# Moving seven ScalarE weight casts between the softmax units of a fused adaLN, attention and expert layer

## The chip, the cores and the metric

The kernel runs on the 8 cores of one Trainium2 chip. The sequence has 1024 tokens; each core computes 128 of them, so each core reads all of x, all weights, and writes 128 rows of 256. No core talks to another. The metric is the device time of the slowest core, in microseconds (us). The time before is 99.18 us, the median of 3 runs (98.97 to 99.31).

## What is computed

One transformer block with adaptive layer norm, all in float32, cut to what matters here:

```python
h = layernorm(x) * (1 + ca) + sa
x = x + ga * attn(h)             # 16 query heads of 16, 4 key/value heads: 4 head groups of 4 heads
h = layernorm(x) * (1 + cb) + sb
logits = h @ router.T + rb       # top 2 of 8 experts, softmax of the two
gate_up = h @ gate_up_proj[e] + b            # per expert 256 -> 2 * 256
act = (clip(up) + 1) * min(gate, 7) * sigmoid(1.702 * gate)
x = x + gb * sum_e score[e] * (act @ down_proj[e] + bd[e])
```

## The kernel before

The work of a core is one straight program per engine, tied by semaphores; the order on each engine is written out by hand. Every engine works its list in order.

**Attention.** After layer norm and the projections, the four head groups are worked as five units: the tuples (0, 0) and (0, 1) are the two halves of the first group (two heads each, so 256 columns), and (1, 1), (2, 1), (3, 1) are the other three groups (512 columns). A unit goes through eight key tiles kt: TensorE multiplies keys and queries (`unit_scores`, L956, into three PSUM banks in turn), ScalarE takes the exponential (`exponentials`, L475), TensorE multiplies by the values (`values`, L971). Ahead of a unit its row maxima are needed: TensorE makes the scores once more for each head and half (`half_scores`, L924), VectorE reduces each to a maximum (`half_max`, L668), splits the four maxima of a group (`split_shift`, the last step L707), TensorE transposes the result (`shift_rows`, L943) and ScalarE copies it (`shifted_queries`, L466). The dictionary `BETWEEN` says, for each unit and key tile, which of these other steps TensorE does between two score matmuls. After a group ScalarE copies its output (`attention_out`, L483), TensorE transposes it (`head_rows`, L981), VectorE sums and normalises it (`normalise_heads`, L677, L679, L681), TensorE transposes again (`attention_rows`, L987), VectorE copies (`attention_columns`, L687) and TensorE projects (`project_out`, L1000).

**Gate/up weights.** The second stage multiplies in a two-part format: a high part and the rest. Each of the 8 experts has 2 blocks, 16 parts in all, numbered i = 0 to 15, each 128x512. The high part is a cast: `gu_high_part(i)` on ScalarE (L489) for i below `GU_HIGH_ACT` = 8, on VectorE (L692) for i from 8 to 15, where `HIGH_AT_DVE` puts two after the last maxima, three after `normalise_heads(1)` and three after `normalise_heads(2)` with its `attention_columns(0)`. The low part is a subtraction on GpSimd (POOL), `gu_low_part(i)` (L368), which waits for cast i.

**ScalarE's order.** Part 0 is cast ahead of the first exponential. `HIGH_AT` says after which exponential, as (unit, part, kt), each of parts 1 to 7 is cast. The list is read inside ScalarE's loop over units and key tiles, right behind the exponential and ahead of a copy that belongs to the same kt.

**POOL's order** from there on: low parts 0 to `GU_HIGH_FIRST` - 1 = 3; then the chain of the gates (L376, L379, L381, L384), the gating of the output projection (L389), the biased input (L391, L393, read by TensorE's `residual`, L994); then low parts 4 to 15; and last `inverse_deviation(PAIRS, ...)`, the power that gives the reciprocal deviation of the second layer norm (L325). This last one waits for VectorE's variance (L571), and VectorE's normalisation (L575) waits for it, and behind that the whole expert stage (L1065 to L1137 on TensorE, then the output L817, L820).

**SP's queue** issues all loads. The one that hangs on this order is the second half of the down weights (L304), which overwrites `gu_first`, the source of parts 0 to 3, and waits until POOL has done four low parts; its first reader is expert 4's down projection.

Of the kernel before, what the change touches and what calls it, by code (L numbers as in the profile page):

```python
# [63 lines left out]

GU_HIGH_FIRST = 4
GU_HIGH_ACT = 8
HIGH_AT = {(0, 0, 0): (1,), (0, 0, 4): (2,), (0, 0, 7): (3,), (0, 1, 1): (4,), (0, 1, 4): (5,),
           (0, 1, 5): (6,), (1, 1, 0): (7,)}
EXPERT_BUFS = 4

HIGH_AT_DVE = ((8, 9), (10, 11, 12), (13, 14, 15))
# [7 lines left out]
def adaln_block(nc, first, x, wmod_a, wmod_b, wqkv, rows, wout, rwt, bgu, bdown, wgu, wdown, out):  # L79

    with ExitStack() as ctx:
# [319 lines left out]
        def _(act):  # L401
# [83 lines left out]
            def gu_high_part(i):  # L485

                e, c = divmod(i, C)
                act.wait_ge(gu_in[e // 2], 16)
                nc.scalar.copy(gu_high[:, e, c, :], w_gu[e // 2][:, e % 2, c, :]).then_inc(gu_hi, 1)  # L489
# [3 lines left out]
            for (u, part), unit in BETWEEN.items():  # L493
                for kt in range(KT):
                    exponentials(u, kt, part)
                    if (u, part, kt) == (0, 1, 1):
                        act.wait_ge(gates_full, 2 * C)
                        nc.scalar.copy(gates_raw[:, :, :], ps[:, 6, :].rearrange("p (b d) -> p b d", b=2)).then_inc(gates_evac, 1)
                    for i in HIGH_AT.get((u, part, kt), ()):
                        gu_high_part(i)  # L500
# [693 lines left out]
```

## Time and profile before

| | before |
|---|---|
| median of 3 runs | 99.18 us (98.97 to 99.31) |
| the profiled execution | 98.94 us |
| span of its slowest core (core 2), which all rows below are from | 97.2 us |
| spans of the eight cores | 94.3 to 97.2 us |
| TensorE busy in the span | 82.9 us |
| VectorE, ScalarE, POOL busy | 62.9, 48.6, 42.8 us |

The time of an execution is 1.7 us above the span of its slowest core. All times below are in us from the start of the span. The attention units fill about 32 to 64 us, the output projection and second layer norm 64 to 72 us, the experts 72 to 94 us. Consecutive instructions of one engine overlap at their ends in the record, so the distance between starts of two neighbours is shorter than a duration: a cast of ScalarE lasts 0.61 to 0.69 us, but the next instruction starts 0.51 us after it.

### The profile page before, as it was taken

What the parts mean: (1) busy time and instruction counts of PE and PEld (TensorE: products, weight loads), DVE (VectorE), ACT (ScalarE), POOL (GpSimd) and SP (SyncE); (2) the same over time, 40 slices, a digit from 0 to 9 for tenths busy, and PEclk for the clock granted to TensorE, in tenths of its full rate; (3) what the DMA queues carried; (4) which work ended last, traced back from release to release, by engine and by line L of the source; (5) the groups of instructions that cost most, each with busy time, mean ns of one, the idle gap of its engine ahead of it and who ended that gap; (6) DMA issues with size and microseconds to landing.
All of it is one profiled execution on the core that took longest, in us unless ns stands there. A gap on an engine that the chain in (4) does not pass through costs nothing.

```text
span 97.2 us, 1621 instructions; the slowest of 8 cores (94.3 to 97.2 us)
## 1 busy us (share of the span) xinstructions
PE 82.9 (85%) x525; PEld 63.4 (65%) x525; DVE 62.9 (65%) x170; ACT 48.6 (50%) x108; POOL 42.8 (44%) x46
## 2 busy tenths in 40 slices
PE   0670399999997999999999999994999999999970
PEld 0660499797985988555644546462898878688850
DVE  0243635799989889879998374787469494446221
ACT  5000401545467889989676989620132643328310
POOL 7320320699200478999999869596200000000000
PEclk9999999999999999999999999999999999999999
DMA  2699999964997800697000000000000000000001
GB/s 51 110 79 240 376 200 296 350 258 118 354 320 199 331 3 3 236 341 293 0 0 0 0 7 0 0 3 0 0 7 0 0 0 0 3 0 0 0 0 54
DMA packets 2648, 10.28 MB, mean 106 GB/s; under 512 B 440, under 2 KB 704, under 8 KB 1744
## 3 DMA queue, kind: packets, MB, share of 16 engines
q1 hardware_dynamic: 2640, 10.18, 34.0%
q8 instruction: 4, 0.07, 0.3%
q14 instruction: 4, 0.03, 0.1%
HBM read 10.05 MB, written 0.13 MB: 105 GB/s over the span
## 4 chain that ended last, share of the span: by engine, by line
PE 67%; DVE 11%; DMA 9%; ACT 7%; issue 2%; SPq 1%; DVEq 0%
PE ps L956 9%; DMA w_mod_a<-in_wmod_a 9%; PE ps L971 9%; PE ps L1119 7%; PE ps L924 5%; PE ps L827 4%; PE ps L1096 4%; PE ps L1097 4%; PE ps L1101 4%; PE ps L867 3%; PE ps L857 3%; DVE neg_half L668 3%; PE ps L833 2%; PE ps L981 2%; ACT probs L475 2%; DVE qx L654 2%
## 5 line engine op out<-in xcount | busy, mean ns | idle before, releaser
L668 DVE TENSOR_REDUCE neg_half<-ps 128x1 f32<-128x512 f32 x32 | 20.4, 684 | 2.4 <-PE ps L924 2.2
L475 ACT ACTIVATE probs<-ps 128x512 f32<-128x512 f32 (+1 forms) x40 | 19.2, 521 | 3.4 <-PE ps L956 3.0
L956 PE MATMUL ps<-queries,keys 128*128 128x512 f32 (+1 forms) x40 | 15.3, 417 | 0.2 <-ACT probs L475 0.2
L368 POOL TENSOR_TENSOR queries<-early,gu_high 128x512 fp32r<-128x512 f32 x8 | 10.8, 1372 | 2.4 <-DVE gu_high L692 2.4
L924 PE MATMUL ps<-keys,queries 128*128 128x512 f32 x32 | 11.5, 421 | 0.3 <-ACT queries L438 0.3
L833 PE MATMUL ps<-first_sb 128*128 128x128 f32 x48 | 8.4, 333 | 3.3 <-DMA first_sb<-in_first 3.3
L956 PEld LDWEIGHTS ps<-queries,keys 128*128 128x128 f32 x40 | 7.3, 188 | 6.0 <-issue 2.5
L325 POOL TENSOR_TENSOR rstd<-var_eps,minus_half 128x2 f32<-128x2 f32 (+1 forms) x5 | 3.7, 735 | 14.9 <-DVE var_eps L571 14.9
L833 PEld LDWEIGHTS ps<-first_sb 128*128 128x128 f32 x48 | 7.8, 244 | 3.4 <-DMA first_sb<-in_first 3.3
L971 PE MATMUL ps<-probs,v_op 128*32 128x256 f32 x128 | 9.6, 389 | 0.0
L368 POOL TENSOR_TENSOR gu_low_own<-gu_first,gu_high 128x512 fp32r<-128x512 f32 x4 | 5.1, 1283 | 9.0 <-ACT gu_high L489 9.0
L827 PE MATMUL ps<-silu_rep,w_mod_a 128*128 128x1 f32 x16 | 3.5, 351 | 4.5 <-DMA w_mod_a<-in_wmod_a 4.5
L539 ACT COPY probs<-ps 128x256 f32<-128x256 f32 x8 | 3.0, 372 | 7.8 <-PE ps L1110 7.7
L793 DVE SCALAR_TENSOR_TENSOR probs<-probs,ps 128x256 f32<-128x256 f32 x8 | 3.3, 417 | 5.4 <-ACT probs L532 5.4
L827 PEld LDWEIGHTS ps<-silu_rep,w_mod_a 128*128 128x128 f32 x16 | 3.5, 330 | 4.8 <-issue 4.8
L411 ACT ACTIVATE early<-x_sb,minus_mean,rstd 128x256 f32<-128x256 f32 x4 | 2.4, 599 | 8.2 <-DVE minus_mean L588 8.2
L924 PEld LDWEIGHTS ps<-keys,queries 128*128 128x128 f32 x32 | 5.8, 188 | 1.0 <-issue 0.5
L1096 PE MATMUL ps<-gu_high,keys 128*128 128x512 f32 x16 | 6.4, 401 | 0.0
L692 DVE CAST gu_high<-early 128x512 fp32r<-128x512 f32 x8 | 5.5, 736 | 0.0
L564 DVE BATCH_NORM_STATS2 stats<-x_sb 128x6 f32<-128x256 f32 x8 | 3.0, 417 | 3.8 <-DMA x_sb<-in_x 3.8
L971 PEld LDWEIGHTS ps<-probs,v_op 128*32 128x32 f32 x128 | 2.8, 108 | 4.0 <-ACT probs L475 2.1
L867 PEld LDWEIGHTS ps<-w_qkv,early 128*128 128x128 f32 x32 | 4.5, 224 | 1.1 <-ACT early L418 0.6
(141 smaller groups left out, 175.3 us busy)
## 6 DMA issues: line engine op xcount, KB each, us to landing
early<-in_wgu SPq DMA_DIRECT2D x3, 1024.0 KB, 5.8
x_sb<-in_x SPq DMA_DIRECT2D x4, 256.0 KB, 8.1
w_mod_b<-in_wmod_b SPq DMA_DIRECT2D x1, 1024.0 KB, 11.1
gu_first<-in_wgu SPq DMA_DIRECT2D x1, 1024.0 KB, 13.1
w_mod_b<-in_wdown SPq DMA_DIRECT2D x1, 1024.0 KB, 5.9
gu_first<-in_wdown SPq DMA_DIRECT2D x1, 1024.0 KB, 7.3
w_mod_a<-in_wmod_a SPq DMA_DIRECT2D x1, 512.0 KB, 9.0
w_qkv<-in_wqkv SPq DMA_DIRECT2D x1, 384.0 KB, 8.0
```

The lines of the kernel that those rows point to most:

```text
L368: nc.gpsimd.tensor_tensor(gu_low[e][:, c, :], w_gu[e // 2][:, e % 2, c, :], gu_high[:, e, c, :].bitcast(F32), ALU.subtract).then_inc(gu_lo, 1)
L475: nc.scalar.activation(probs[:, quad % PROB_BUFS, kt % 4, cols], ps[:, MAX_BANKS + n % SCORE_BANKS, cols], ACT.Exp, scale=1.0 / HD).then_i ...
L668: nc.vector.tensor_reduce(neg_half[:, n, half:half + 1], ps[:, at % MAX_BANKS, :], AXIS_X, ALU.max, negate=True).then_inc(max_done, 1)
L692: nc.vector.tensor_copy(gu_high[:, e, c, :], w_gu[e // 2][:, e % 2, c, :]).then_inc(gu_hi_dve, 1)
L827: last = nc.tensor.matmul(col, w[:, c, at:at + P], silu_rep[:, c, 0:1], start=(c == 0), stop=(c == C - 1))
L833: nc.tensor.matmul(ps[:, bank, 0:P], ident, ident, start=True, stop=True)
L867: last = nc.tensor.matmul(ps[:, 4 + half, at:at + 2 * KV], hT[:, c, t * P:(t + 1) * P], w_qkv[:, c, D:QKV], start=(c == 0), stop=(c == C - 1))
L924: nc.tensor.matmul(ps[:, at % MAX_BANKS, :], q_max[:, g, i, :], k_op[:, g // 2, half * BLK:(half + 1) * BLK], start=True, stop=True).then_ ...
L956: nc.tensor.matmul(ps[:, MAX_BANKS + n % SCORE_BANKS, cols], k_op[:, u // 2, kt * P:(kt + 1) * P], q_exp[:, u, heads, :].rearrange("p i t ...
L971: last = nc.tensor.matmul(ps[j * VW:(j + 1) * VW, 6, cols], v_op[:, 4 * part + j, u, :], probs[:, quad % PROB_BUFS, j, cols], start=(part ...
L1096: nc.tensor.matmul(ps[:, bank, :], h2_high[:, c, :], gu_high[:, e, c, :], start=False, stop=False)
L1119: last = nc.tensor.matmul(ps[:, 0, 0:D], actT[:, e % 2, c, :], w_down(e)[:, c, :], start=False, stop=(e == EXPERTS - 1 and c == IC - 1))
```

## The change

Only the dictionary `HIGH_AT` changes. Parts are cast in the same order; the places move.

```diff
-HIGH_AT = {(0, 0, 0): (1,), (0, 0, 4): (2,), (0, 0, 7): (3,), (0, 1, 1): (4,), (0, 1, 4): (5,),
-           (0, 1, 5): (6,), (1, 1, 0): (7,)}
+HIGH_AT = {(0, 0, 0): (1,), (0, 1, 5): (2,), (1, 1, 0): (3,), (1, 1, 2): (4,), (1, 1, 4): (5,),
+           (1, 1, 6): (6,), (2, 1, 0): (7,)}
```

| part | cast before, behind the exponential of | cast after, behind the exponential of |
|---|---|---|
| 1 | (0, 0), kt 0 | (0, 0), kt 0 |
| 2 | (0, 0), kt 4 | (0, 1), kt 5 |
| 3 | (0, 0), kt 7 | (1, 1), kt 0 |
| 4 | (0, 1), kt 1 | (1, 1), kt 2 |
| 5 | (0, 1), kt 4 | (1, 1), kt 4 |
| 6 | (0, 1), kt 5 | (1, 1), kt 6 |
| 7 | (1, 1), kt 0 | (2, 1), kt 0 |

No instruction is added or taken away, and the order on VectorE, POOL, TensorE and SP is as before.

## Rows read from the trace of the kernel before

**Rows 1.** The chain that ended last: start, length, engine and line.
```profile
35.58 0.51 ACT gu_high L489
...
37.21 0.51 ACT gu_high L489
...
38.75 0.52 ACT gu_high L489
...
65.85 1.29 DVE attn L681
```
**Rows 2.** Timeline of TensorE: start, length, line, tiles, count, idle before.
```profile
38.94 0.47 PE L924 MATMUL ps<-keys,queries 128*128 128x512 f32 x1
39.61 0.38 PE L956 MATMUL ps<-queries,keys 128*128 128x256 f32 x1 [0.21 <-ACT probs L475]
40.71 0.60 PE L943 MATMUL ps<-first_sb,qx 128*128 128x128 f32 x4
46.52 0.60 PE L943 MATMUL ps<-first_sb,qx 128*128 128x128 f32 x4
67.28 0.30 PE L987 MATMUL ps<-first_sb,attn 128*128 128x128 f32 x1 [1.26 <-DVE attn L681]
```
**Rows 3.** Timeline of ScalarE, same columns, first and second head group.
```profile
37.10 0.62 ACT L489 CAST gu_high<-gu_first 128x512 fp32r<-128x512 f32 x1
37.60 0.67 ACT L475 ACTIVATE probs<-ps 128x256 f32<-128x256 f32 x2
...
42.93 0.60 ACT L475 ACTIVATE probs<-ps 128x512 f32<-128x512 f32 x1 [0.43 <-PE ps L956]
43.42 0.61 ACT L489 CAST gu_high<-early 128x512 fp32r<-128x512 f32 x1
43.93 1.57 ACT L475 ACTIVATE probs<-ps 128x512 f32<-128x512 f32 x3
...
47.15 0.59 ACT L466 CAST queries<-ps 128x512 fp32r<-128x512 f32 x1 [0.45 <-PE ps L943]
...
48.72 0.60 ACT L475 ACTIVATE probs<-ps 128x512 f32<-128x512 f32 x1 [0.48 <-PE ps L956]
49.72 1.29 ACT L475 ACTIVATE probs<-ps 128x512 f32<-128x512 f32 x2 [0.41 <-PE ps L956]
51.42 1.29 ACT L475 ACTIVATE probs<-ps 128x512 f32<-128x512 f32 x2 [0.40 <-PE ps L956]
```
**Rows 4.** Timeline of POOL, same columns, from low part 3 to the end.
```profile
37.80 1.28 POOL L368 TENSOR_TENSOR gu_low_own<-gu_first,gu_high 128x512 fp32r<-128x512 f32 x1 [0.34 <-ACT gu_high L489]
39.04 1.94 POOL L376 TENSOR_SCALAR w_mod_a<-gates_raw 128x512 f32<-128x512 f32 x1
...
48.70 2.52 POOL L368 TENSOR_TENSOR gu_low_own<-early,gu_high 128x512 fp32r<-128x512 f32 x2
51.18 2.57 POOL L368 TENSOR_TENSOR queries<-early,gu_high 128x512 fp32r<-128x512 f32 x2
54.12 2.71 POOL L368 TENSOR_TENSOR queries<-early,gu_high 128x512 fp32r<-128x512 f32 x2 [0.37 <-DVE gu_high L692]
57.78 4.15 POOL L368 TENSOR_TENSOR queries<-early,gu_high 128x512 fp32r<-128x512 f32 x3 [0.96 <-DVE gu_high L692]
63.01 1.41 POOL L368 TENSOR_TENSOR queries<-early,gu_high 128x512 fp32r<-128x512 f32 x1 [1.07 <-DVE gu_high L692]
64.37 2.67 POOL L368 TENSOR_TENSOR keys<-early,gu_high 128x512 fp32r<-128x512 f32 x2
69.61 0.57 POOL L325 TENSOR_TENSOR rstd<-var_eps,minus_half 128x1 f32<-128x1 f32 x1 [2.57 <-DVE var_eps L571]
```
**Rows 5.** Timeline of VectorE, same columns.
```profile
39.69 0.17 DVE L707 TENSOR_REDUCE qx<-max_parts 128x4 f32<-128x8 f32 x1
...
57.62 0.42 DVE L692 CAST gu_high<-early 128x512 fp32r<-128x512 f32 x1
57.96 1.54 DVE L692 CAST gu_high<-early 128x512 fp32r<-128x512 f32 x1
...
65.85 1.28 DVE L681 TENSOR_TENSOR attn<-summed,rden 128x64 f32<-128x64 f32 x1
```
**Rows 6.** Timeline of POOL in narrow windows: single low parts beside VectorE's casts.
```profile
59.18 1.48 POOL L368 TENSOR_TENSOR queries<-early,gu_high 128x512 fp32r<-128x512 f32 x1
60.63 1.30 POOL L368 TENSOR_TENSOR queries<-early,gu_high 128x512 fp32r<-128x512 f32 x1
```
**Rows 7.** The page's slices: TensorE's granted clock, in tenths, 40 slices.
```profile
PEclk9999999999999999999999999999999999999999
```

## The prediction

> **What bounds the kernel now.** I read the chain that ended last first, then the timelines of the engines where it changes hands. In the first head group the chain lies on ScalarE, and three of its links there are the casts that the change moves, about 0.51 us each [rows 1]. In the second group and up to 62 us it lies on TensorE. From 64 to 69 us it is a relay between engines, with one link that is out of proportion: VectorE's small multiplication L681, 1.28 us [rows 1, 5] where its size deserves far less. It starts at 65.85, in the middle of POOL's last low part (the pair that starts at 64.37 and lasts 2.67, so ends at 67.04), and ends 0.09 us behind it [rows 4, 5]. So an operation of VectorE on SBUF waits for POOL's running one. The same is seen on the cast at 57.96: 1.54 us against 0.42 for its neighbour, while POOL's part that began at 57.78 ran until 59.18 [rows 4 to 6]. After 69 us the chain needs the reciprocal deviation, POOL's very last instruction, at 69.61. POOL had been idle for 2.57 us before it [rows 4]. That idle time, and the smaller ones before it, are what the change draws on.
>
> **First group: what is taken off ScalarE.** Four casts leave the stretch from 35.5 to 40.5 us: parts 2 and 3, and parts 4 and 5; the one behind (0, 1), kt 5 stays as a place. That is 4 x 0.51 = 2.0 us of ScalarE. The path gets less. What comes next on TensorE is `shift_rows` at 40.71, and its input, VectorE's L707, is done at 39.69 + 0.17 = 39.86 [rows 2, 5], on a run of maxima that no cast touches. So at most 40.71 - 40.0 = 0.7 us. Nearly all of it is to be had: TensorE's L924 at 38.94 waits for those maxima and stays, but the score matmul at 39.61 waited for a ScalarE exponential [rows 2] that now comes earlier, and moves to about 39.2; the values step behind it had waited for one too. I take 0.65 us, within 0 and 0.7.
>
> **Second group: what is put on ScalarE.** The exponential of (1, 1), kt 0 waited for TensorE at 42.93 [rows 3], so it moves with it, to 42.28. From there to the copy L466, which started at 47.15, ScalarE now has five exponentials, the copy of the output and three casts: 6 x 0.48 + 3 x 0.51 = 4.4 us, so the copy starts at about 46.7. TensorE has its input ready at 46.52 + 0.60 = 47.12 [rows 2], less 0.65 = 46.47. So the third cast (part 5), which stands right before this copy, sticks out by 0.2 us, and the gain left is 47.15 - 46.7 = 0.45 us. The casts of parts 6 and 7 stand where exponentials are 1.00 us apart (48.72 to 49.72; the second of the pair at 49.72 starts at 50.42, and the next at 51.42) with 0.40 and 0.41 us of idle time [rows 3]: 0.48 + 0.51 = 0.99 fits, at no cost. If that cover were gone, each would cost its 0.51. The bounds for the whole of ScalarE's part are thus a gain of 0.7 us and a gain of 0 (the casts of parts 6 and 7 sticking out by 0.2 us each as well); I carry 0.45, as TensorE's own work fills the chain from there to 62 us.
>
> **POOL: what waits for the moved casts.** This is the large term. POOL's low part 3 stands ahead of the gates chain, which stands ahead of low parts 4 to 15, which stand ahead of the reciprocal deviation. Part 3 was cast at 37.10 [rows 3] and is now cast at 42.28 + 0.49 = 42.77: 5.67 us later. Everything on POOL behind it moves: low part 4 from 48.70 to 54.37. (POOL's wait for part 2 is hidden in this.) The cast parts 4 to 7 are all there by 51 us, and VectorE's parts 8 and 9 by 54, so POOL doesn't wait again. Its idle time behind 48.70 was 0.37 + 0.96 + 1.07 + 2.57 = 4.97 us [rows 4]. The delay is larger by 5.67 - 4.97 = 0.70 us. So with its operations as long as they are now, POOL alone puts the reciprocal deviation 0.70 us later.
>
> They will not be as long as now. Undisturbed, two low parts take 2.48 us from 48.70 to 51.18, 1.24 each, and 12 would take 14.9. The 12 took 67.04 - 48.70 - 2.40 of idle = 15.94, so 1.06 us are collisions: parts that ran beside a VectorE cast are 1.36 to 1.45 us from start to start (57.78 to 59.18 is 1.40, 59.18 to 60.63 is 1.45) [rows 4, 6], 0.15 us each. Before, half of VectorE's 8 casts fell in POOL's idle gaps. After, POOL has no gaps between 54.4 and its end, so each cast and each L681 meets it: 8 casts and 2 or 3 multiplications, 10 x 0.15 = 1.5 us, 0.4 more than now (casts 8 and 9 hit the gates chain and push part 4 to about 54.5). Bounds: 0 more, and 0.7 more if each costs 0.2. POOL's end is then 54.4 + 14.9 + 1.5 = 70.8, against a need at 69.61: the step is 1.1 us late.
>
> **VectorE: what waits for POOL.** The same collisions, seen from the other side. Each cast of VectorE waits for POOL's running part and is let in at its end, as at 57.96 [rows 5]. With POOL busy throughout I take it that a part is let in behind each cast, so they alternate. Counting from L681 of group 1 at about 56.6, let in at the end of part 5 (57.0): casts 10, 11 and 12 at the ends of parts 6, 7 and 8; L681 of group 2 at the end of part 9; casts 13, 14 and 15 at the ends of 10, 11 and 12; and L681 of group 3, which is on the path, at the end of part 13. That is ten parts from 54.5, 10 x 1.24 + 8 x 0.15 = 13.6, so 68.1; it ended at 67.13 before [rows 5]. This line is 1.0 to 1.1 us late too. The two meet at the reciprocal deviation and don't add. TensorE's `attention_rows(0)` and its values matmuls are held some 0.5 us by casts 10 to 12, which takes the gain of 0.45 back at 62 us; nothing is lost on top of it, since the last group's output then comes at the old time and waits for VectorE. The gain on ScalarE thus reaches the end only as the 0.65 by which part 3 is not even later.
>
> The Trainium skill, SBUF — State Buffer, section "SBUF: two separate sides", says that VectorE and GpSimd share one pair of ports as an exclusive lock, held for the whole instruction by whichever started first, the other being fully blocked. By that, VectorE's waits are as long as I take them. Its section "A bandwidth-pool intuition that's wrong (but worth ruling out)" has the blocked side start about 115 ns behind VectorE's end, which by that page would cost POOL a whole cast each time and not 0.15 us; the rows here disagree, and rival 3 has what it would come to.
>
> **Other queues.** SP's load of the second down weights waits for four low parts: 5.7 us later, from 39.1 to 44.8, some 7 us to land, and expert 4 needs it after 85 us: nothing. The gated output weights and biased input on POOL end at 54.4 in place of 48.7, and are first read at 59.7 by `residual`: nothing, 5 us of cover. L681 of group 0 may wait up to 1.3 us more for the longer gates operations; VectorE's idle time of 0.4 to 0.5 us before the maxima of head 15 takes most of it.
>
> **The sum.** Profiled execution 98.94 us, plus 1.1 us at the reciprocal deviation, everything behind it unchanged: 100.0. The median of the runs stands 0.24 above this execution, so I predict 99.18 + 1.1 = 100.3 us.
>
> **The rivals.** (1) POOL is not late: a gain. If VectorE's casts cost POOL nothing, part 15 ends at 54.4 + 14.9 = 69.3, near the new need of 69.61 - 0.45 = 69.16, and the time is 98.94 - 0.3, on the median 98.9, down to 98.7 if L681 also meets POOL at a better moment than now (1.05 of its 1.28 us was waiting). The point from which it decides: collisions of under 0.3 us in all, where the rows show 1.06 already. For it speaks only that POOL's records are rough. 6 in 100. (2) The casts in the second group cost ScalarE all that the first group gave: then part 3 is later by 0.45 to 0.65 more, POOL ends at 71.3, and the time is 99.18 + 1.6 = 100.8. For it speaks that three of the engine's idle times there are only 0.4 to 0.5 us; against it that each cast has one of its own. 13 in 100. (3) A cast shuts POOL out for its whole 0.42 us: 10 x 0.42 = 4.2 of collisions in place of 1.5, so 2.7 us more, 103.0. Against it the part at 59.18, 0.20 us longer than a free one although a cast was let in as it began. 4 in 100. (4) VectorE loses one more turn to POOL ahead of the last L681, for instance if L681 of group 1 is not let in ahead of part 6: one part of 1.4 us more, 101.7. 10 in 100. (5) TensorE's clock: its idle time of 1.26 us at 67.28 [rows 2] becomes about 2.4 us; should the granted clock fall to 1.2 GHz, the expert stage would pay microseconds. On this core it stayed at 2.4 GHz, its upper level, through the 1.26 us [rows 7]. 3 in 100.
>
> **How the numbers follow.** The forecast (between 0.7 and 1.4 us slower: 99.8 to 100.7) has 60 in 100. The range is 99.5 to 101.4: it reaches below 99.8 for collisions no more frequent than now and a part 4 somewhat earlier, and up through rival 2, and leaves out rivals 1, 3, 4 and 5 for the most part. Of this kernel a measurement can tell about 0.3% (0.3 us) from no change. Faster by more than that: 5 in 100, most of rival 1. Within it: 7 in 100, the rest of rival 1 and a little of cases between. Slower: 88 in 100.
>
> **What would show it right or wrong.** In the changed kernel: no cast on the chain between 35 and 40 us and `shift_rows` at about 40.1; ScalarE's L466 of the second group at 46.7; low part 3 starting near 43.5 and low part 4 near 54.4; POOL without gaps from there; the casts L692 of VectorE mostly 1.3 to 1.8 us long; the last L681 ending near 68.2; POOL's L325 starting near 70.7 with next to no idle time before it. The prediction is wrong if POOL's parts stay at 1.24 us from start to start, or if L325 starts before 69.8.

## The result, and the profile after

| | before | after |
|---|---|---|
| median of four runs | 99.25 us (98.97, 99.18, 99.31 and 108.62) | 101.48 us (101.31 to 101.76) |
| ratio of the runs | | 1.029, 95% interval 1.0255 to 1.0326 |
| profiled execution | 98.94 us | 101.59 us |
| span of its slowest core | 97.2 us (core 2) | 99.8 us (core 4) |
| VectorE, ScalarE, POOL busy | 62.9, 48.6, 42.8 us | 67.2, 48.6, 43.2 us |

The change makes the kernel 2.2 us slower by the medians and 2.9% slower by the recorded ratio (the runs in the table alone give 2.2 to 2.4%; the profiled executions are 2.65 us apart). In some executions the cores of one die run at a lower granted clock and the time is some per cent longer, as in the run of 108.62 us; the ratios, and the ranges given below for runs of changed kernels, leave such executions out where they matter. I had forecast 100.3 us and a range up to 101.4: the direction held, the size and the range did not.

The two slowest cores began the attention at different moments (0.4 us apart, from the loads), so I compare stretches and not clock times. The scale step of the second layer norm on VectorE, L721, stands ahead of every cast that the change moves; it starts at 33.84 before (core 2) and at 33.45 after (core 4). From it I count to the end of the last L681, to the start of POOL's L325, from there to the start of the modulation L744 on VectorE, and from that to the end. Medians of the eight cores of one profiled execution each, in us:

| stretch | before | after |
|---|---|---|
| L721 to the end of the last L681 | 33.28 | 34.69 |
| L721 to L325 | 35.76 | 37.24 |
| L325 to L744 | 1.65 | 2.72 (1.64 to 3.25) |
| L744 to the end | 25.91 | 25.91 |

Within a row the cores agree to 0.1 us before; after, they do so only in the first row and the last. There are thus two losses. The last L681 ends 1.4 us later on all cores, and L325 with it. The other loss differs from core to core: from L721 to L744 it is 37.4 us on every core before; after, it is 38.8 on two cores and 40.1 to 40.5 on the other six, so those six lose another 1.3 to 1.6 us, in part ahead of L325 (which is at 37.17 to 37.27 on five cores and at 37.50 to 37.78 on three). The slowest core pays both, 3.0 us, and began 0.4 us earlier: that is the 2.65 us between the two profiled executions.

**The first loss.** POOL's timeline of the changed kernel, core 4; columns as in [rows 4]:

```profile
43.25 1.29 POOL L368 TENSOR_TENSOR gu_low_own<-gu_first,gu_high 128x512 fp32r<-128x512 f32 x1 [1.84 <-ACT gu_high L489]
44.50 1.94 POOL L376 TENSOR_SCALAR w_mod_a<-gates_raw 128x512 f32<-128x512 f32 x1
...
54.20 2.70 POOL L368 TENSOR_TENSOR gu_low_own<-early,gu_high 128x512 fp32r<-128x512 f32 x2
56.85 11.21 POOL L368 TENSOR_TENSOR queries<-early,gu_high 128x512 fp32r<-128x512 f32 x8
68.03 2.48 POOL L368 TENSOR_TENSOR keys<-early,gu_high 128x512 fp32r<-128x512 f32 x2
70.72 0.57 POOL L325 TENSOR_TENSOR rstd<-var_eps,minus_half 128x1 f32<-128x1 f32 x1 [0.20 <-DVE var_eps L571]
```

The idle times of [rows 4] behind low part 4 (0.37, 0.96, 1.07, 2.57) are gone but for 0.20 us. Twelve low parts run in one piece from 54.20 to 70.51.

VectorE's timeline in narrow windows beside it. Casts 8 and 9 take 0.95 us each beside POOL's gates operations, and each of casts 10 to 15 now waits for a low part and takes 1.34 to 1.55 us, where five of all eight took 0.42 us before, as the one at 57.62 [rows 5]:

```profile
56.54 0.44 DVE L681 TENSOR_TENSOR attn<-summed,rden 128x64 f32<-128x64 f32 x1
56.91 1.55 DVE L692 CAST gu_high<-early 128x512 fp32r<-128x512 f32 x1
58.38 1.52 DVE L692 CAST gu_high<-early 128x512 fp32r<-128x512 f32 x1
59.82 1.54 DVE L692 CAST gu_high<-early 128x512 fp32r<-128x512 f32 x1
61.28 0.43 DVE L677 TENSOR_REDUCE summed<-ps 128x68 f32<-128x272 f32 x1
...
61.96 0.64 DVE L681 TENSOR_TENSOR attn<-summed,rden 128x64 f32<-128x64 f32 x1
...
67.54 0.61 DVE L681 TENSOR_TENSOR attn<-summed,rden 128x64 f32<-128x64 f32 x1
```

The chain that ended last has moved accordingly, from TensorE to these casts (start, length, engine and line; between 42 and 62 us it was on TensorE before, but for one copy of ScalarE):

```profile
58.38 2.98 DVE gu_high L692 x2
61.36 0.36 DVE summed L677
...
62.72 4.22 DVE gu_high L692 x3
66.94 0.36 DVE summed L677
```

**The second loss.** TensorE's timeline at the end of the attention, core 4:

```profile
68.30 0.30 PE L987 MATMUL ps<-first_sb,attn 128*128 128x128 f32 x1 [2.46 <-DVE attn L681]
...
69.33 2.56 PE L1065 MATMUL ps<-b_gu,pick 128*128 128x512 f32 x5
71.69 1.85 PE L833 MATMUL ps<-first_sb 128*128 128x128 f32 x10
73.38 0.38 PE L1073 MATMUL ps<-first_sb,gates_raw 128*128 128x128 f32 x2
```

The idle time before L987 is 2.46 us, against 1.26 before [rows 2]. On core 1 of the same execution, with the same idle time of 2.46 us, the granted clock stayed at its upper level there, and the same two groups take 1.51 and 1.27 us:

```profile
69.30 1.51 PE L1065 MATMUL ps<-b_gu,pick 128*128 128x512 f32 x5
70.65 1.27 PE L833 MATMUL ps<-first_sb 128*128 128x128 f32 x10
71.76 0.38 PE L1073 MATMUL ps<-first_sb,gates_raw 128*128 128x128 f32 x2
```

L325 starts at 70.72 on core 4 and 70.61 on core 1, but L1073 at 73.38 and at 71.76: 2.66 against 1.15 us. The row of the granted clock in the page's slices, of the slowest core, shows one dip where before there was none [rows 7]:

```profile
PEclk9999999999999999999999999999589999999999
```

The 5 and the 8 cover 69.9 to 74.9 us. Six of the eight cores have such a dip to the lower level, 1.2 GHz; they are the six that lose the additional 1.3 to 1.6 us.

### The profile page after: what moved, and what is told of

Same layout as the page of the kernel before. It is cut to its first block, busy times and chain, and to the rows that moved or that the text cites. A ratio compares the mean times of both kernels' runs of the same rounds, so it can differ in the third digit from the quotient of the medians.

```text
span 99.8 us, 1621 instructions; the slowest of 8 cores (97.4 to 99.8 us)
## 1 busy us (share of the span) xinstructions
PE 84.2 (84%) x525; PEld 64.4 (65%) x525; DVE 67.2 (67%) x170; ACT 48.6 (49%) x108; POOL 43.2 (43%) x46
## 4 chain that ended last, share of the span: by engine, by line
PE 54%; DVE 23%; DMA 9%; ACT 6%; issue 3%; SPq 1%; POOL 1%; DVEq 0%
DMA w_mod_a<-in_wmod_a 9%; DVE gu_high L692 7%; PE ps L1119 7%; PE ps L956 6%; PE ps L924 5%; PE ps L827 4%; PE ps L971 4%; PE ps L1097 4%; PE ps L1096 4%; PE ps L1101 4%; DVE neg_half L668 3%; PE ps L1065 3%; PE ps L833 3%; PE ps L857 3%; ACT probs L475 2%
## 5 line engine op out<-in xcount | busy, mean ns | idle before, releaser
L833 PE MATMUL ps<-first_sb 128*128 128x128 f32 x48 | 9.0, 350 | 2.9 <-DMA first_sb<-in_first 2.9
L833 PEld LDWEIGHTS ps<-first_sb 128*128 128x128 f32 x48 | 8.5, 263 | 3.1 <-DMA first_sb<-in_first 2.9
L692 DVE CAST gu_high<-early 128x512 fp32r<-128x512 f32 x8 | 10.5, 1361 | 0.0
L325 POOL TENSOR_TENSOR rstd<-var_eps,minus_half 128x2 f32<-128x2 f32 (+1 forms) x5 | 3.7, 734 | 12.2 <-DVE var_eps L571 12.2
L1096 PE MATMUL ps<-gu_high,keys 128*128 128x512 f32 x16 | 6.4, 401 | 0.0
L1101 PE MATMUL ps<-gu_high,keys 128*128 128x512 f32 x16 | 5.0, 394 | 0.0
```

The source lines that it names most:

```text
L692: nc.vector.tensor_copy(gu_high[:, e, c, :], w_gu[e // 2][:, e % 2, c, :]).then_inc(gu_hi_dve, 1)
L833: nc.tensor.matmul(ps[:, bank, 0:P], ident, ident, start=True, stop=True)
L1096: nc.tensor.matmul(ps[:, bank, :], h2_high[:, c, :], gu_high[:, e, c, :], start=False, stop=False)
L1101: last = nc.tensor.matmul(ps[:, bank, :], h2_low[:, c, :], gu_high[:, e, c, :], start=False, stop=(c == C - 1))
```

## Experiments

The theory: 1.5 us come from POOL, which got its gates chain and low parts 5.9 us later and now collides with VectorE all the way; the rest comes from TensorE's clock, which fell because the idle time in front of L987 doubled. The rivals: the three casts added to ScalarE in the second group cost the time; the fall of the clock costs nothing on the path; POOL's order alone, without the collisions, explains the loss. Medians of runs are compared with the kernel before on the same chip. The stretches are counted as above.

### e1_after_warm: the changed kernel, TensorE kept busy

```diff
             head_rows(G - 1)
-            keep_warm(2, 4)
+            keep_warm(2, 12)
```

> The changed kernel with 12 in place of 4 of the small warming products after the last group's transpose, in the stretch in which TensorE stood idle for 2.46 us. Theory (two costs: 1.1 us from VectorE and POOL waiting for each other, and about 1.2 us because TensorE's granted clock fell to 1.2 GHz after the long idle time on six of eight cores): no fall of the clock there, VectorE's and POOL's rows unchanged, 100.3 us. Rival (the clock in that stretch costs nothing on the path, all of the 2.2 us is the port and POOL's order): 101.4 us, unchanged.

100.34 us (100.04 to 100.45), before 98.65; ratio 1.016 (1.009 to 1.023). TensorE's timeline, core 4:

```profile
64.73 2.84 PE L833 MATMUL ps<-first_sb 128*128 128x128 f32 x24
68.18 0.30 PE L987 MATMUL ps<-first_sb,attn 128*128 128x128 f32 x1 [0.60 <-DVE attn L681]
...
69.22 1.51 PE L1065 MATMUL ps<-b_gu,pick 128*128 128x512 f32 x5
```

L721 to L325 is 37.10 to 37.22 on the eight cores, as in the changed kernel where the clock held; L325 to L744 is 1.64 or 1.65 on all eight. Sixteen more small matmuls, whose products nobody uses, take back the whole second loss and leave the whole first one. The rival without a price for the clock falls. The 100.34 us meet the 100.3 that I expected only because the kernel before was faster in these runs than the 99.18 that I counted from: the loss left is 1.6 us by the ratio, not 1.1.

### e2_before_nowarm: the same idle time, in the kernel before

```diff
             head_rows(G - 1)
-            keep_warm(2, 4)
```

> The kernel before without the four warming products behind the last group's transpose; TensorE's idle time there grows from 1.26 to about 2.3 us, and nothing else changes. Theory (idle time alone makes the clock fall): the clock falls to 1.2 GHz between 67 and 73 us on several cores, the time is 100.2 to 100.5 us. Rival (the fall in the changed kernel came from something else, as the casts): 99.2 us.

100.18 to 101.16 us, before 98.65; ratio 1.020 (1.011 to 1.029), which is 1.9 us. Core 4:

```profile
66.53 0.45 PE L987 MATMUL ps<-first_sb,attn 128*128 128x128 f32 x1 [2.13 <-DVE attn L681]
...
68.02 2.69 PE L1064 MATMUL ps<-b_gu,pick 128*128 128x512 f32 x5
70.52 2.33 PE L833 MATMUL ps<-first_sb 128*128 128x128 f32 x10
```

(L1064 is L1065, one line up.) The end of the last L681 is where it was, 33.27 behind L721. By the median core L325 is 0.58 us later (0 to 0.7), because on six cores the projection ahead of it runs at the lower clock, and L325 to L744 is 2.99. Idle time of 2.1 us alone, with none of the moved casts, brings the fall, on all eight cores in this execution. It costs more than I had expected: 0.58 + 1.34 = 1.9 us by the stretches too. (The profiled execution took 101.79 us, longer than the others; I rest the place of the fall on it, and the amount on the times of the others.)

### e3_after_gates_first: the changed casts, POOL not held by part 3

```diff
-GU_HIGH_FIRST = 4
+GU_HIGH_FIRST = 2
```

(against the changed kernel)

> The changed kernel with GU_HIGH_FIRST 2 in place of 4: POOL does the gates chain ahead of low parts 2 and 3, so it isn't held by the cast of part 3. Theory (the loss starts at POOL's wait for the cast of part 3): POOL regains its slack, low part 4 starts near 51, the last L681 ends as before or earlier, no clock fall; 98.8 to 99.3 us. Rival (the three casts added to ScalarE's second group cost the time): still above 101 us.

98.30 us (98.20 to 98.56), before 98.65; ratio 0.995 (0.992 to 0.998). POOL, core 6:

```profile
38.68 1.94 POOL L376 TENSOR_SCALAR w_mod_a<-gates_raw 128x512 f32<-128x512 f32 x1 [3.40 <-ACT gates_raw L498]
...
59.18 4.13 POOL L368 TENSOR_TENSOR queries<-early,gu_high 128x512 fp32r<-128x512 f32 x3 [0.37 <-DVE gu_high L692]
...
69.05 0.57 POOL L325 TENSOR_TENSOR rstd<-var_eps,minus_half 128x1 f32<-128x1 f32 x1 [1.34 <-DVE var_eps L571]
```

All eight casts of ScalarE stand where the change put them, and both losses are gone: L325 is at 35.27 behind L721 (35.76 before, 37.24 after), with the clock full behind it. The loss hangs on POOL's order, that is on what has to wait behind low part 3, and not on the casts as work of ScalarE. (The time is below the 98.8 to 99.3 us that I expected, again counted from 99.18; against the kernel before of the same runs it is 0.5% less.)

### e4_before_late47: parts 4 to 7 moved, 2 and 3 not

```diff
-HIGH_AT = {(0, 0, 0): (1,), (0, 0, 4): (2,), (0, 0, 7): (3,), (0, 1, 1): (4,), (0, 1, 4): (5,),
-           (0, 1, 5): (6,), (1, 1, 0): (7,)}
+HIGH_AT = {(0, 0, 0): (1,), (0, 0, 4): (2,), (0, 0, 7): (3,), (1, 1, 0): (4,), (1, 1, 2): (5,),
+           (1, 1, 4): (6,), (1, 1, 6): (7,)}
```

> One part of the change alone: parts 2 and 3 cast where they were before, parts 4 to 7 moved to the second group (behind kt 0, 2, 4 and 6 of (1, 1)). POOL's gates chain starts as before, and ScalarE has the same casts in the second group as in the changed kernel. Theory: no loss; TensorE reaches the second group 0.3 to 0.6 us earlier, the last L681 meets POOL at another moment (0 to 1.3 us of wait): 98.3 to 99.5 us. Rival (casts in the second group are what costs): above 101 us.

98.49 us (98.24 to 98.82), before 98.65; ratio 0.998 (0.995 to 1.001). L325 is at 35.54 behind L721, 0.22 us earlier than before. The second group's casts on ScalarE, four of them here, cost nothing, which ends that rival; and the relief of the first group is worth 0.2 us at the end, too little for these runs to tell from none.

### e5_after_no_late_casts: six of VectorE's casts left out

```diff
-                nc.vector.tensor_copy(gu_high[:, e, c, :], w_gu[e // 2][:, e % 2, c, :]).then_inc(gu_hi_dve, 1)
+                dve.wait_ge(gu_zero, 1)
+                if i >= 10:
+                    nc.vector.tensor_reduce(gu_high[:, e, c, 0:1], w_gu[e // 2][:, e % 2, c, 0:4], AXIS_X,
+                                            ALU.max).then_inc(gu_hi_dve, 1)
+                else:
+                    nc.vector.tensor_copy(gu_high[:, e, c, :], w_gu[e // 2][:, e % 2, c, :]).then_inc(gu_hi_dve, 1)
```

(against the changed kernel; not shown: the semaphore `gu_zero` and POOL's early zeroing of these high parts, which updates it)

> The changed kernel without VectorE's casts of parts 10 to 15 (each is replaced by a maximum over 4 elements with one input, and POOL zeroes those high parts once while it is idle early on, so the output is not the reference's). POOL starts low part 4 as late as in the changed kernel. Counted from the scale step of the second layer norm on VectorE (L721), L325 started at 35.77 before and at 37.2 after. Theory (0.3 of the 1.45 us is POOL's order alone, the rest are VectorE's casts and POOL's parts waiting for each other): POOL's parts at 1.24 us, L325 at 36.0 to 36.2, the last L681 ends at 32.0 to 33.3, clock mostly kept, 98.9 to 99.5 us. Rival (POOL's lateness alone makes the loss, the port hardly matters): L325 still at 36.9 or later, above 100 us.

101.21 to 102.52 us, before 99.21; ratio 1.026 (1.018 to 1.033). It is as slow as the changed kernel, by neither mechanism that I had offered. VectorE, core 4 (L682 is L681, moved down by a line):

```profile
56.42 0.46 DVE L682 TENSOR_TENSOR attn<-summed,rden 128x64 f32<-128x64 f32 x1
...
60.98 4.70 DVE L682 TENSOR_TENSOR attn<-summed,rden 128x64 f32<-128x64 f32 x1
```

and POOL:

```profile
56.75 8.84 POOL L368 TENSOR_TENSOR queries<-early,gu_high 128x512 fp32r<-128x512 f32 x7
66.02 1.30 POOL L368 TENSOR_TENSOR queries<-early,gu_high 128x512 fp32r<-128x512 f32 x1 [0.43 <-DVE gu_high L695]
```

The multiplication of group 2 waited from 60.98 until POOL's run ended at 65.59, past the ends of three parts, 4.7 us, on all eight cores (4.67 to 4.72). POOL's parts ran at 1.26 us and stopped only because low part 13 waited for VectorE, which was stuck behind this multiplication. L325 comes 37.73 to 37.78 us behind L721 on four cores. On the other four the clock fell in the long wait (on core 4 from 65.2 to 72.0 us), and it comes at 38.95 to 39.69. The run doesn't split the first loss as it was meant to. It shows that "let in at the end of the running part", on which the prediction rests, isn't a rule.

### e9_after_narrow_casts: the same casts, 64 of 512 columns

```diff
-                nc.vector.tensor_copy(gu_high[:, e, c, :], w_gu[e // 2][:, e % 2, c, :]).then_inc(gu_hi_dve, 1)
+                dve.wait_ge(gu_zero, 1)
+                n = 64 if i >= 10 else 2 * INNER
+                nc.vector.tensor_copy(gu_high[:, e, c, 0:n], w_gu[e // 2][:, e % 2, c, 0:n]).then_inc(gu_hi_dve, 1)
```

(against the changed kernel, with the zeroing of the run before)

> The changed kernel with VectorE's casts of parts 10 to 15 cut to 64 of 512 columns (POOL zeroes those high parts once early on, so the output is not the reference's). They still need the port but hold it for a fraction of the time. In the run without these casts the L681 of group 2 waited 4.7 us, past three ends of POOL's parts. Theory (each cast that is let in behind a part opens POOL's run, and the next operation of VectorE gets in too): the narrow casts and both L681 are let in one per part, L681 under 1.3 us; POOL's parts near 1.3 us from start to start, L325 at 36.5 to 36.9 behind L721. Rival (a multiplication that meets POOL's run in this place is shut out whatever stood before it): L681 of group 2 again at 4 us or more.

100.5 us in its one run, before 98.95. VectorE and POOL, core 7:

```profile
56.95 3.85 DVE L695 CAST gu_high<-early 128x64 fp32r<-128x64 f32 x3
...
61.40 0.70 DVE L682 TENSOR_TENSOR attn<-summed,rden 128x64 f32<-128x64 f32 x1
```

```profile
54.25 2.69 POOL L368 TENSOR_TENSOR gu_low_own<-early,gu_high 128x512 fp32r<-128x512 f32 x2
...
69.59 0.57 POOL L325 TENSOR_TENSOR rstd<-var_eps,minus_half 128x1 f32<-128x1 f32 x1
```

With a narrow cast back in each place, the multiplication of group 2 takes 0.69 to 0.72 us on seven of the eight cores. On core 4 of the same execution it takes 4.42 us, as in the run without the casts:

```profile
60.45 4.42 DVE L682 TENSOR_TENSOR attn<-summed,rden 128x64 f32<-128x64 f32 x1
```

It started there 27.91 us behind L721, between the 27.90 of core 7 and the 27.93 of core 2, where it was let in, and the same three casts stood before it. My theory, that a cast opens POOL's run for what follows, thus held on seven cores and failed on one. L721 starts at 33.50 on core 7, so L325 is at 36.09, as on the other six (36.07 to 36.14): lower than I had expected, 1.15 us less than in the changed kernel and 0.33 more than before. So on these cores 0.3 us of the first loss remain when POOL starts its parts just as late but the casts are narrow; 1.1 to 1.2 us come with the width of the casts, POOL's twelve parts lasting 15.2 us in place of 16.3 beside them and VectorE's own turns being shorter too. The time of the run says less: on core 7, the slowest, the clock fell behind an idle time of 1.80 us, and L325 to L744 is 3.24 there.

### e6_after_part3_at_015: half the lateness

```diff
-HIGH_AT = {(0, 0, 0): (1,), (0, 1, 5): (2,), (1, 1, 0): (3,), (1, 1, 2): (4,), (1, 1, 4): (5,),
+HIGH_AT = {(0, 0, 0): (1,), (0, 1, 1): (2,), (0, 1, 5): (3,), (1, 1, 2): (4,), (1, 1, 4): (5,),
```

> The changed kernel with part 2 cast behind (0, 1), kt 1 and part 3 behind (0, 1), kt 5, so that the cast of part 3 is about 2.3 us later than before and not 5.9. Theory (POOL had 4.97 us of idle time to give, and the loss starts beyond it): POOL's low part 4 is 2.5 us later than before, L325 at 35.2 to 35.8 behind L721, no fall of the clock, 98.2 to 98.9 us. Rival (any lateness of part 3 costs, in proportion): 0.6 us slower than before, 99.3 us.

(against the changed kernel)

99.31 us (98.99 to 99.80), before 99.21; ratio 1.001 (0.998 to 1.004). The time is above my 98.2 to 98.9, and the rival's 0.6 us more than before lies outside the interval too. POOL's low part 4 starts at 52.25 on core 4, 17.96 behind L721 (34.29): 3.1 us later than before (14.86), a bit more than the 2.5 expected. POOL's last idle time is 1.34 us. L325 is at 36.03, 0.27 later than before, outside my bracket, and with the clock full. Half the lateness costs less than a fifth of the first loss: it is not proportional, but the free part is not the whole 4.97 us either, since the collisions begin as soon as the gaps are gone (casts 10 to 12 take 4.46 us here, 2.22 in the kernel before).

### e8_before_casts_early and e7_after_gates_first_casts_early: dealing out VectorE's casts anew

```diff
-HIGH_AT_DVE = ((8, 9), (10, 11, 12), (13, 14, 15))
+HIGH_AT_DVE = ((8, 9, 10, 11), (12, 13, 14), (15,))
```

(against the kernel before; e7 has `((8, 9, 10), (11, 12, 13), (14, 15))` on top of e3)

> The kernel before with VectorE's casts dealt out 4, 3 and 1 in place of 2, 3 and 3. POOL's two idle times of about 1 us in front of parts 10 and 13 are filled, so it ends earlier. Theory (the last L681 waits only for a part that is running): POOL's last part ends near 65.2, L681 takes 0.23 in place of 1.28 us, L325 1.0 us earlier behind L721 (34.8), TensorE's idle time shorter; 97.6 to 98.0 us. Rival (the earlier casts wait for POOL's parts and hold VectorE's sums of groups 1 and 2, and through them TensorE): no gain, 98.6 us or more.

> The changed kernel with the gates chain ahead of low parts 2 and 3, and VectorE's casts dealt out 3, 3 and 2 in place of 2, 3 and 3. With the gates chain first the last group's sum was late by VectorE's casts by 0.4 us. Theory: with two casts there in place of three, it starts on TensorE's word, L325 at 34.5 to 35.3 behind L721 against 35.27, 97.6 to 98.3 us. Rival (the third cast now stands ahead of the sum of group 1 and holds it, and all shifts): 98.5 us or more.

e8: 98.29 us (98.14 to 98.35), before 99.21; ratio 0.991 (0.987 to 0.994). L325 is at 34.98 behind L721, against 35.76, for the reason given; the time is 0.3 us above the bracket that I gave:

```profile
65.42 0.44 DVE L677 TENSOR_REDUCE summed<-ps 128x68 f32<-128x272 f32 x1 [0.96 <-PE ps L981]
66.11 0.22 DVE L681 TENSOR_TENSOR attn<-summed,rden 128x64 f32<-128x64 f32 x1
```

The last multiplication takes 0.22 us in place of 1.28 [rows 5]: no part of POOL is running.

e7: 99.65 us (99.40 to 100.16), ratio 1.004 (1.002 to 1.007). My theory fell and the rival held: L325 is at 36.33, 1.06 later than in e3. The third cast ahead of group 1's sum shifts everything behind it by a turn, L677 of group 2 comes at 62.34 on core 3 and TensorE waits 0.87 us for it, and the last L681 takes 1.14 us.

### e10_before_both: a version that beats both kernels

e4's `HIGH_AT` and `HIGH_AT_DVE = ((8, 9, 10, 11), (12, 13), (14, 15))`.

> A version meant to beat both: the kernel before with parts 4 to 7 cast in the second group as in e4_before_late47, and VectorE's casts dealt out 4, 2 and 2. Theory (the gains add: 0.25 us from ScalarE, 0.8 us from a last L681 that doesn't wait, less what casts 14 and 15 hold up): L325 at 34.6 to 35.1 behind L721, 97.9 to 98.3 us where the kernel before has 99.2. Rival (the casts hold VectorE's sums and the gains don't add): 35.3 or later, 98.6 us or more.

97.86 us (97.46 to 98.82), before 98.95; ratio 0.990 (0.985 to 0.994). L325 is at 34.81 behind L721, 0.95 us earlier than before. It is 1.0% faster than the kernel before. By the stretches the theory holds, the gains of e4 and e8 add almost in full (0.22 and 0.78 alone, 0.95 together). The times can't tell it from e8 alone, 0.990 against 0.991.

## Why the prediction was right or wrong

**The clock: the step that failed.** Rival 5 had the right mechanism, idle time that doubles and a granted clock that falls to 1.2 GHz, and I gave it 3 in 100 and left it out of the range. The reasoning was "on this core it stayed at 2.4 GHz through the 1.26 us", which says nothing about 2.4 us. Six of eight cores fell in the profiled execution, at 2.39 to 2.47 us of idle time, and e1 takes the loss away by filling that time alone. With that stretch filled, the changed kernel is 1.6% above the one before, 100.8 us counted from 99.18 and inside the range; so the term that I put at nothing is what carried the time out of it. With eight cores and the time of the slowest one, a thing that befalls any core is almost sure to count. I also had its place wrong: not the expert stage but the bias and warming matmuls ahead of it, L1065 and L833, pay, 2.66 in place of 1.15 us on core 4, and the clock is back before the experts start (L744 to the end is 25.91 in both). This is 1.3 to 1.6 us on the six cores, 1.5 on the slowest.

**The step at L325: right in kind, short by 0.4.** Part 3 is cast 42.57 - 33.45 = 9.12 behind L721, against 37.10 - 33.84 = 3.26 before [rows 3]: 5.86 later where I had 5.67. The reason is that the relief of the first group was oversized: `shift_rows` moved by 0.46 us (39.86 - 33.45 = 6.41 against 40.71 - 33.84 = 6.87 [rows 2]), not 0.65. Seen from POOL, the account closes: low part 4 comes 20.75 behind L721 against 14.86, 5.89 later, less the 4.97 of idle time [rows 4], plus 0.20 of idle time left, plus longer parts. These took 70.51 - 54.20 = 16.31 us against 15.94, 0.37 more, where I had said 0.4. The sum is 5.89 - 4.97 + 0.20 + 0.37 = 1.49, and 37.27 - 35.77 = 1.50 is measured on this pair of cores. I had 1.1 (by its own terms, 54.4 + 14.9 + 1.5 against 69.61, it should have been 1.2).

**VectorE's turns: right as counted, and not a rule.** Casts 10 to 15 and the L681 of groups 2 and 3 are let in one per part, at the ends that I had listed, the last at the end of part 13. The clock times agree by luck (L681 ends at 68.15, L325 starts at 70.72, and I had 68.2 and 70.7), as this core began the attention 0.4 us earlier: behind L721, L681 ends 1.41 us later than before where I had 1.0 to 1.1. The two lines nearly meet at L325, as I had said, but VectorE's comes last: POOL had been idle for 0.09 to 0.74 us there on all eight cores, and L325 starts 2.5 us behind the end of the last L681 wherever the clock has not fallen by then, before, after and in e1. The way on from that L681 was also read too narrowly. In both kernels the chain of the profile goes over TensorE's matmuls, which stand ahead of L1073 in its list, and not over L325; here before:

```profile
67.28 0.32 PE ps L987
...
68.66 1.14 PE ps L1065 x5
69.80 1.11 PE ps L833 x10
```

So L325 marks the step but does not make it; the late L681 does. And e5 shows one multiplication passed over three times, so the count was right for this kernel and would have been wrong for a neighbour of it. The Trainium skill, SBUF — State Buffer, section "SBUF: two separate sides", has one exclusive lock for the pair, held for the whole instruction. The casts of 1.52 to 1.55 us behind parts of 1.28 to 1.48 agree. The 4.7 us wait does not follow from it, as three parts ended in that time; nor does a run of parts without a gap count as one holding, since on seven cores of e9 operations of VectorE were let in all along such a run.

**Rival 3, a cast shuts POOL out for its whole length, fell.** A disturbed part is 1.45 us from start to start (58.13 to 59.58), a free one 1.26, so 0.2 us each, half of the cast's 0.42 and a little above my 0.15. The 115 ns that the prediction took from the Trainium skill, SBUF — State Buffer, section "A bandwidth-pool intuition that's wrong (but worth ruling out)", were measured there on a DMA whose descriptors GpSimd writes; this subtraction of POOL loses less than a whole cast:

```profile
56.85 1.32 POOL L368 TENSOR_TENSOR queries<-early,gu_high 128x512 fp32r<-128x512 f32 x1
58.13 1.48 POOL L368 TENSOR_TENSOR queries<-early,gu_high 128x512 fp32r<-128x512 f32 x1
59.58 1.49 POOL L368 TENSOR_TENSOR queries<-early,gu_high 128x512 fp32r<-128x512 f32 x1
```

**ScalarE's second group: cover as forecast, gain smaller.** ScalarE's copy for the third group moved from 47.15 - 33.84 = 13.31 to 13.05, a gain of 0.26 where I had carried 0.45:

```profile
45.99 0.66 ACT L489 CAST gu_high<-early 128x512 fp32r<-128x512 f32 x1
46.50 0.64 ACT L466 CAST queries<-ps 128x512 fp32r<-128x512 f32 x1
...
48.11 0.60 ACT L475 ACTIVATE probs<-ps 128x512 f32<-128x512 f32 x1 [0.48 <-PE ps L956]
48.61 0.61 ACT L489 CAST gu_high<-early 128x512 fp32r<-128x512 f32 x1
49.12 1.29 ACT L475 ACTIVATE probs<-ps 128x512 f32<-128x512 f32 x2
```

The cast of part 5 stands right before it, as said, and part 6 fits between two exponentials (1.01 us apart). Rival 2, that the second group costs all that the first one gave, is refuted by e4. Rival 4, one more lost turn, did not happen here but did in e7, and three were lost in e5. Rival 1, a gain, did not happen.

**SP's load and the gates' readers** were at no cost, as forecast: the stretch from L744 to the end is the same to 0.01 us.

What stays open: why the multiplication in e5 is passed over at 61.8, 63.1 and 64.3 us, when the one of group 1 was let in at 56.8 among the parts of the same kernel. Neither the operation that stands before it nor the moment at which it arrives settles it: core 4 of e9 had both as its neighbours, to 0.02 us, and was passed over until POOL's run ended.

## What to carry to other kernels

Ask of a moved step who waits for it in a fixed order, and follow that engine's list to its last instruction: 0.5 us casts moved by 6 us ate 5 us of idle time on an engine that looked 44% busy, because every step of VectorE then had to wait for one of its parts. Idle time of an engine that shares a port is a buffer for the other one: when the gaps close, the price is paid on both sides. And where a wait on TensorE grows beyond what the traces have shown to be harmless, give the fall of its clock a real chance and a place in the range, the more so when the slowest of eight cores sets the time.

## What the runs showed of the hardware

- VectorE's multiplication with two inputs in SBUF took 4.67 to 4.72 us on all eight cores, 0.22 us when nothing of POOL runs (e8), while POOL ran seven subtractions back to back, past the ends of three of them (e5). With narrow casts ahead of it the same one took 0.69 to 0.72 us on seven cores and 4.42 us on the eighth (e9).
- Around an idle time of 2.13 to 2.47 us on TensorE the granted clock fell to 1.2 GHz on most cores (six of eight after, all eight in e2), and around 1.8 us on two of seven (e9); with 0.60 to 0.70 us (e1), 1.26 us (before) and 1.34 us (e6) it did not fall in that place on any core. At the lower level the five bias matmuls took 2.56 us for 1.51 and ten small ones up to 2.33 for 1.27.
- Where the clock holds and no operation is passed over, the stretches repeat to 0.1 us from core to core, so that one profile resolves 0.2 us (e4), which ten timed runs, spread over 0.6 us, can't.
